# Layer normalisations of a two-layer decoder: one pass of statistics for two of them, another one placed in the next batch's attention

**Profiler page.** The page is one execution under the profiler, slowest core; times in us unless marked ns, Lnnn a source line. Parts: engine busy times, 40 slices in busy tenths (PEclk is TensorE's granted clock), DMA queues, the critical chain, the costliest instruction groups (busy, mean ns, idle before and its releaser), DMA issues.

```text
span 1866.5 us, 24130 instructions
## 1 busy us (share of the span) xinstructions
PE 1645.4 (88%) x9156; PEld 980.8 (53%) x9156; DVE 1370.8 (73%) x2243; ACT 809.3 (43%) x1363; POOL 842.6 (45%) x543
## 2 busy tenths in 40 slices
PE   3998888999997787899998878899999887889988
PEld 2446636445446545544545644654554564465455
DVE  4895686786886688688696679678779567867854
ACT  3442382443543274344452437344454245614421
POOL 2554361664563244266455224246555432416640
PEclk9999958999999899899999989899999998989999
DMA  8000220010001210001000220000100022000000
GB/s 348 1 1 1 85 62 13 1 68 12 1 1 59 55 35 1 19 1 68 12 1 1 80 45 23 19 1 1 68 12 1 1 80 57 12 6 1 1 1 6
DMA packets 30554, 58.92 MB, mean 32 GB/s; under 512 B 19233, under 2 KB 24105, under 8 KB 27880
## 3 DMA queue, kind: packets, MB, share of 16 engines
q1 hardware_dynamic: 29848, 56.61, 9.1%
q0 software_dynamic: 592, 0.77, 0.2%
HBM read 45.84 MB, written 11.53 MB: 31 GB/s over the span
## 4 chain that ended last, share of the span: by engine, by line
PE 70%; DVE 16%; ACT 5%; issue 3%; POOL 2%; DMA 1%; SPq 1%; DVEq 0%; ACTq 0%; POOLq 0%
PE ps L533 66%; ACT arena L1149 2%; DVE negm L1515 2%; PE ps L647 2%; PE ps L836 1%; DVE x L1420 1%; DVE arena L1464 1%; POOL rstd L434 1%; DVE arena L1388 1%; DMA arena_r<-k_scratch 1%; DVE stats L1190 1%; DVE over_sum L1305 1%; ACT arena L1063 1%; DVE arena L1454 1%; DVE negm L1385 1%
## 5 line engine op out<-in xcount | busy, mean ns | idle before, releaser
L456 POOL TENSOR_TENSOR arena<-arena 128x1024 f32<-128x1024 f32 x224 | 544.1, 2429 | 413.1 <-ACT arena L1063 394.7
L533 PE MATMUL ps<-arena_r 64*128 64x512 f32 (+3 forms) x2744 | 553.3, 434 | 41.5 <-DMA arena_r<-k_scratch 26.6
L1063 ACT ACTIVATE arena<-ps 128x1024 f32<-128x1024 f32 (+1 forms) x288 | 294.9, 1024 | 370.7 <-PE ps L533 370.7
L533 PEld LDWEIGHTS ps<-arena_r 64*128 64x128 f32 (+2 forms) x2744 | 260.7, 188 | 332.5 <-issue 141.2
L1297 DVE TENSOR_REDUCE minus_max<-ps 128x2 f32<-128x1024 f32 x224 | 269.4, 1203 | 111.1 <-PE ps L533 111.0
L533 PE MATMUL ps<-arena 128*64 128x512 f32 (+1 forms) x1152 | 297.8, 614 | 0.0
L1305 DVE RECIPROCAL over_sum<-ps 128x256 f32<-128x256 f32 x128 | 221.6, 1740 | 91.0 <-PE ps L533 91.0
L1149 ACT ACTIVATE arena<-ps,negm 128x512 f32<-128x512 f32 x256 | 174.3, 702 | 100.1 <-DVE negm L1515 100.1
L1515 DVE TENSOR_REDUCE negm<-ps 128x1 f32<-128x512 f32 x256 | 166.1, 678 | 52.2 <-PE ps L533 52.1
L503 POOL TENSOR_TENSOR arena<-arena,ident 128x512 f32<-128x512 f32 x64 | 81.3, 1271 | 207.4 <-ACT arena L1149 149.6
L434 POOL TENSOR_TENSOR rstd<-veps,neg_half 128x2 f32<-128x2 f32 (+1 forms) x52 | 35.3, 693 | 224.7 <-DVE veps L1199 224.7
(11 more groups left out here) (238 smaller groups left out, 2315.5 us busy)
## 6 DMA issues: line engine op xcount, KB each, us to landing
att_w<-w_scratch SPq DMA_DIRECT2D x7, 3072.0 KB, 10.3
arena_r<-q_scratch SPq DMA_DIRECT2D x16, 256.0 KB
arena_r<-k_scratch SPq DMA_DIRECT2D x32, 128.0 KB
w_scratch<-arena SPq DMA_DIRECT2D x1, 3072.0 KB, 15.3
w_scratch<-att_w SPq DMA_DIRECT2D x1, 3072.0 KB, 21.9
att_wo<-woA_dram SPq DMA_DIRECT2D x4, 512.0 KB, 3.4
att_wo<-woE_dram SPq DMA_DIRECT2D x4, 512.0 KB, 11.9
q_scratch<-arena SPq DMA_DIRECT2D x8, 192.0 KB, 2.8
```

The source lines that it names most:

```text
L456: nc.gpsimd.tensor_tensor(acc[p % 2][0:r], first[0:r], pt[(nk * p + k) % SLOTS][0:r], ALU.add).then_inc(s["padd"], 1)
L533: return pe.matmul(out, lhsT, rhs, start=start, stop=stop, skip_group_check=True)
L1063: nc.scalar.activation(pt[i % SLOTS][0:n].rearrange("p (hh t) -> p hh t", hh=2), ps[0:n, 0:2, :], ACT.Exp).then_inc(s["prob"], 1)
```

**Starting point.**

- median of 3 runs: 1872.54 us (1868.45 to 1877.65)
- profiled execution: 1867.81 us, span 1866.5 us
- TensorE (PE) busy: 1645.4 us, 88%
- VectorE (DVE) busy: 1370.8 us, 73%
- ScalarE (ACT) busy: 809.3 us, 43%
- GpSimd (POOL) busy: 842.6 us, 45%
- granted clock of TensorE: 0.946 of full speed
- chain that ended last: PE 70%, DVE 16%, ACT 5%, issue 3%, POOL 2%

**Reference program.**

```python
def _layernorm(x, axis=-1, eps=1e-05):
    m = jnp.mean(x, axis=axis, keepdims=True)
    v = jnp.var(x, axis=axis, keepdims=True)
    return (x - m) / jnp.sqrt(v + eps)
...
    x = _layernorm(x + _L0_attn_ref(x, ...), axis=-1)                # norm 1: 16 heads of 64
    x = _layernorm(x + _L0_xattn_ref(x, ctx_1024, ...), axis=-1)     # norm 2: 16 heads of 8
    x = _layernorm(x + _L0_ffn_ref(x, ...), axis=-1)                 # norm 3: 8 experts
    x = _layernorm(x + _L1_attn_ref(x, ...), axis=-1)                # norm 4: diagonal attention
    x = _layernorm(x + _L1_xattn_ref(ctx_1024, x, ...), axis=-1)     # norm 6; inside, x and ctx
    x = _layernorm(x + _L1_ffn_ref(x, ...), axis=-1)                 #   are normalised once more
    return x
...
# _L1_xattn_ref(x=ctx, latents=x): its own normalisations, with rsqrt(v + 1e-05) * w + b
        xn = _layernorm(x, ln1_w, ln1_b)          # norm 0: the context
        ln = _layernorm(latents, ln2_w, ln2_b)    # norm 5: the output of norm 4
        kv_input = jnp.concatenate([xn, ln], axis=-2)
```

**Change tried.** Norm 5 has the input of norm 4 only: the mean of a normalised row is zero and its variance v/(v + eps), so both come from one pass of statistics over `res`. `x0` (normalised twice) is made first, with the root of v(1 + eps) + eps²; `x1` (normalised once) is made after the keys are split. TensorE's idle products go from 16 and 11 to 14 and none. Norm 6 of batch b - 1 takes its statistics in pair 1 of A of batch b and is applied in pair 2; the context's norm takes them in pair 3 and is applied in pair 4. GpSimd's roots, its clearing of `v_m` and its copies into it stand after its additions of pairs 1, 3 and 4. After the last batch norm 6 stays where it was.

```diff
 # GpSimd
-                inverse_roots(b, 0)
-                if b:
-                    pool.wait_ge(att["E"]["resid"], past(att["E"]["resid"]))
-                nc.gpsimd.memset(v_m, 0.0).then_inc(B_["vzero"], 1)
...
                 for p in range(PAIRS):
                     add_probs(att["A"], TT, p)
+                    if p == 1 and b:
+                        batch[0] = b - 1
+                        inverse_roots(b - 1, 6)
+                        batch[0] = b
+                    if p == 3:
+                        inverse_roots(b, 0)
+                        if b:
+                            pool.wait_ge(att["E"]["resid"], past(att["E"]["resid"]))
+                        nc.gpsimd.memset(v_m, 0.0).then_inc(B_["vzero"], 1)
+                    if p == 4:
+                        pool.wait_ge(B_["vzero"], past(B_["vzero"]) + 1)
+                        pool.wait_ge(B_["v"], past(B_["v"]) + 1)
+                        for l in range(4):
+                            ins = nc.gpsimd.tensor_copy(v_m[0:CTX, 4 * l:4 * l + 4, DB * l:DB * l + DB],
+                                                        v_b[:, TH * l:TH * l + TH].rearrange("p (g d) -> p g d", g=4))
+                        ins.then_inc(B_["vm"], 1)
...
-                inverse_roots(b, 4)
+                inverse_roots(b, 4, veps5, rstd5)
                 inverse_roots(b, 5)
                 for p in range(PAIRS):
                     add_probs(att["E"], TT + 1, p)
-                inverse_roots(b, 6)
+            inverse_roots(b, 6)
 # TensorE
-                stay_warm(16, 5)
+                stay_warm(14, 5)
                 pe.wait_ge(xn_ok, past(xn_ok) + normed(0))
                 pe.transpose(OB[:, 0:CTX], cz[0:CTX, :], ident[0:CTX, 0:CTX]).then_inc(xt_mm, 1)
-                transpose_x(b, 5, x0, 11, 5)
+                transpose_x(b, 4, x0, 0, 5)
 # VectorE
+            def norm_of_norm(src, once, twice):
+
+                norm_stats(src, mv, veps, None, P, HALVES)
+                for h in HALVES:
+                    v.tensor_scalar(veps5[:, h], mv[:, h, 1], 1.0 + EPS, EPS * EPS, ALU.mult, ALU.add).then_inc(var_ok, 1)
+                for h in HALVES:
+                    v.tensor_scalar(veps[:, h], mv[:, h, 1], EPS, None, ALU.add).then_inc(var_ok, 1)
+                apply_norm(4, src, twice, root=rstd5)
...
+                    if nk == TT and p == 1 and b:
+                        dve.wait_ge(att["E"]["resid"], past(att["E"]["resid"]))
+                        batch[0] = b - 1
+                        norm_stats(res, mv, veps, var_ok, P, HALVES)
+                        batch[0] = b
+                    if nk == TT and p == 2 and b:
+                        batch[0] = b - 1
+                        apply_norm(6, res, x6)
+                        batch[0] = b
+                        dve.wait_ge(loaded, past(loaded))
+                    if nk == TT and p == 3:
+                        norm_stats(context, mv, veps, var_ok, CTX, [slice(0, 1)])
+                    if nk == TT and p == 4:
+                        apply_norm(0, context, cz[:].rearrange("p (o d) -> p o d", o=1), CTX, 1)
                     if p >= 1 and nk == TT:
                         reciprocal(p - 1, 0)
-                    elif nk == TT:
+                    if p == 0 and nk == TT:
                         small_heads_kv(b)
-                        if b:
-                            dve.wait_ge(loaded, past(loaded))
-                        norm(b, 0, c_in[:].rearrange("p (o d) -> p o d", o=1), cz[:].rearrange("p (o d) -> p o d", o=1), CTX, 1)
...
-                norm(b, 4, res, x1)
-                dve.wait_ge(xn_ok, past(xn_ok) + normed(4))
-                norm(b, 5, x1, x0)
+                norm_of_norm(res, x1, x0)
...
                 x_lo(b, 4, key32[:], KPAD)
                 if b:
                     experts_norm()
+                apply_norm(5, res, x1)
                 begin_attention(att["E"])
                 attention(b, "E", TT + 1)
                 ins = v.tensor_tensor(res[:], tiles(ps[:, 5, :]), x1[:], ALU.add)
                 ins.then_inc(att["E"]["resid"], 1)
-                dve.wait_ge(att["E"]["resid"], past(att["E"]["resid"]) + 1)
-                norm(b, 6, res, x6)
+            dve.wait_ge(att["E"]["resid"], past(att["E"]["resid"]) + 1)
+            norm(b, 6, res, x6)
```

More of the change, by code:

```diff
@@ L105, in build @@
         mv6, veps6, rstd6 = sb("mv6", [P, TT, 2]), sb("veps6", [P, TT]), sb("rstd6", [P, TT])
+        veps5, rstd5 = sb("veps5", [P, TT]), sb("rstd5", [P, TT])
         negm, sums, rec, diag = (sb(n, [P, TILES]) for n in ("negm", "sums", "rec", "diag"))
@@ L427, in _, with inverse_roots @@
         def _(pool):
-            def inverse_roots(b, k):
+            def inverse_roots(b, k, eps_var=veps, root=rstd):
                 for half in range(2 if k else 1):
@@ L433, in inverse_roots @@
                     pool.wait_ge(var_ok, past(var_ok) + half_normed(k, half))
-                    nc.gpsimd.tensor_tensor(rstd[0:rows, t], veps[0:rows, t], neg_half[0:rows, t], ALU.pow).then_inc(rstd_ok, 1)
+                    nc.gpsimd.tensor_tensor(root[0:rows, t], eps_var[0:rows, t], neg_half[0:rows, t], ALU.pow).then_inc(rstd_ok, 1)
             def expert_inverse_roots():
@@ L1170, in _ @@
             steps = [0]
+            context = c_in[:].rearrange("p (o d) -> p o d", o=1)
             rows = [P] * TT + [CTX]
@@ L1198, in norm_stats, with apply_norm @@
                     link(ins)
-                    v.tensor_scalar(eps_var[0:rows, h], mean_var[0:rows, h, 1], EPS, None, ALU.add).then_inc(ready, 1)
+                    if ready is not None:
+                        v.tensor_scalar(eps_var[0:rows, h], mean_var[0:rows, h, 1], EPS, None, ALU.add).then_inc(ready, 1)
             HALVES = [slice(0, 2), slice(2, 4)]
+            def apply_norm(k, src, dst, rows=P, n=TT, root=rstd):
+                for i, h in enumerate(HALVES if n == TT else [slice(0, n)]):
+                    dve.wait_ge(rstd_ok, past(rstd_ok) + half_normed(k, i))
+                    if k == 6 and i == 0 and batch[0]:
+                        dve.wait_ge(stored, past(stored))
+                    for t in range(h.start, h.stop):
+                        v.tensor_scalar(dst[0:rows, t, :], src[0:rows, t, :], mv[0:rows, t, 0:1], root[0:rows, t:t + 1],
+                                        ALU.subtract, ALU.mult).then_inc(xn_ok, 1)
             def norm(b, k, src, dst, rows=P, n=TT, beside=None):
-                halves = HALVES if n == TT else [slice(0, n)]
-                norm_stats(src, mv, veps, var_ok, rows, halves)
+                norm_stats(src, mv, veps, var_ok, rows, HALVES if n == TT else [slice(0, n)])
                 if beside is not None:
                     beside()
[L1209 to L1215, removed]
+                apply_norm(k, src, dst, rows, n)
+            def norm_of_norm(src, once, twice):
[5 more added lines that the diff above has]
+                apply_norm(4, src, twice, root=rstd5)
             def experts_stats():
```

**Estimate beforehand.** Serial chains, not throughput, were taken to bound both changed places. From 1872.5 us, 12.4 us for the entry of the second attention and 4 us for the changes of batch gave about 1856 us, range 1848 to 1865.

**Effect.** Change in run time: -1.3%.

The changed kernel takes 1846.76 us (median of 4 runs, 1844.87 to 1847.35) against 1871.51 us for the kernel before: ratio 0.9871, 95% interval 0.9856 to 0.9886. The profiled execution took 1846.80 us, 21.0 us less than that of before.

What follows compares the result with a forecast made beforehand.

Steps and rivals of the forecast that it cites:

- the price of a change of batch: At each of three changes of batch: 2.85 us of TensorE waits go, work comes back in pairs, net 1.3 us.
- the first place: Entry of the second attention: removing one of two normalisation passes saves 3.1 us per batch, 12.4 us in four.
- the second: Changes of batch: moving the sixth normalisation and context steps into pairs 1 to 4 saves 4 us in all.
- One pass of statistics instead of two: Entry of the second attention: takes out 3.3 us, less some 0.2 us, so 3.1 us per batch.
- an aggregation that now comes earlier: Entry of the second attention: the second half's aggregation stands ahead of the first root, costing some 0.2 us.
- the 14 idle products: On TensorE at the entry of the second attention: they end before the new x0 does.
- The x1 output: Moved to where VectorE has to wait for the key products; charged nothing.
- TensorE's waits at the change of batch: TensorE stands 1.84 and 1.01 us for row maxima VectorE takes late; both go at three changes, 2.85 us each.
- The payback in the pairs: Pairs 1 to 4: statistics fit idleness, the 1.28 us x6 output delays maxima, context steps cost little; net gain 1.3 us.
- VectorE full: In pairs 1 to 4 VectorE is busy for 13.40 of 14 us, so moved work costs time there.
- the strongest way to a slower kernel: VectorE waits for roots, 2.5 us at seven places, and pays moved work fully; about 1882 us, chance of slower 0.03.
- The waits for GpSimd's roots in pairs 2 and 4: VectorE reaches them before GpSimd finishes its additions, losing 2.5 us at each of seven places.

**Why the direction was right and the gain too small.**

The main cause of the gain is that two serial chains no longer hold TensorE: 12.3 us between the diagonal attention and the second attention, and 9.5 us at the three changes of batch, 21.8 of the 22.1 us between the spans of the two profiled executions (1866.5 and 1844.4 us). That the two places make up nearly all of it is in part luck: the stages that were not changed differ as well, the diagonal stage by 6.8 us less and the second attention by 5.9 us more over the four batches, and cancel out.

**The step that failed is the price of a change of batch.** The forecast of 1856 us counted 12.4 us for the first place and 4 us for the second, 1.3 us at each of three changes; the time is 1846.76 us, just under the range of 1848 to 1865. The first place measured 12.3 us, as forecast. The second measured 9.5 us, 3.0 to 3.4 us at each change: about 2.5 us of the excess are waits and payback that were sized wrong, about 3 us are products behind waits that no longer run at half clock (1.6 us at the first change, 1.4 us in the last projections of the first attention), a term that the forecast did not have. The other 3 us of the gain lie in neither place: the median of the kernel before, 1871.51 us, was 3.7 us above the execution that was traced, and where it lost them no trace shows. With the 21.8 us of the two places alone the time would have been 1849.7 us, inside the range.

**One pass of statistics instead of two: right.** It was forecast to take 3.3 us out of each batch, less 0.2 us for an aggregation that now comes earlier, so 3.1 us. The stretch from the residual to the scaled keys went from 7.81 to 4.74 us, in every batch, and with this part alone in the kernel it was 4.74 to 4.76 us as well. Nothing was lost to the 14 idle products: behind them TensorE still waits 0.21 us for the new x0. The x1 output, placed behind the keys, cost nothing: the stretch that follows kept its 8.1 to 8.5 us.

**TensorE's waits at the change of batch: 2.85 us forecast, 3.4 us measured.** From the residual of the second attention to the first division by the sums in the next batch it took 25.3 us (at two changes of three) and takes 21.9 us. The sum had taken only the two waits that the timeline names on TensorE; the other 0.55 us are not pinned to one wait.

**The payback in the pairs: 1.55 us forecast, 1.3 us measured.** The moved work was to cost that much of the 2.85 us again, in the pairs of heads that now hold it. The statistics fit into VectorE's idle time in pair 1, as forecast; the x6 output made one pair last 13.48 in place of 12.43 us, 1.05 us; the context's output cost 0.2 us.

**The term that was missing is TensorE's granted clock.** The forecast valued the waits at their length alone. In the traces the clock falls from 1.00 to 0.50, the lower of its two levels (2.4 and 1.2 GHz), after TensorE has waited, and the products behind the wait then run slower. Over four traces each, kernels that keep the waits at the change of batch needed 25.3 us for the stretch above seven times and 26.8 to 27.4 us five times; kernels without them needed 21.9 us all twelve times. Busy time by stretch at the first change of batch of the kernel before, the length first, then TensorE's busy time, its granted clock third from the end:

```profile
460.00:461.00 1.00, 0.27 (x4) 0.00 (x0) 0.93 (x4) 0.69 (x1) 0.27 (x1) 1.00 0.00 0
461.00:462.00 1.00, 0.00 (x0) 0.00 (x0) 1.00 (x2) 0.33 (x1) 0.00 (x0) 0.84 0.00 0
462.00:463.00 1.00, 0.91 (x4) 0.47 (x6) 0.93 (x6) 0.00 (x0) 0.00 (x0) 0.50 0.00 0
```

The same over 13 us at this change, with a fall, and at the second, without one:

```profile
457.00:470.00 13.00, 10.88 (x52) 4.96 (x50) 8.47 (x26) 3.07 (x3) 7.43 (x10) 0.74 0.12 40
908.00:921.00 13.00, 9.86 (x58) 5.17 (x57) 9.73 (x27) 4.51 (x5) 7.51 (x10) 1.00 0.12 42
```

The end of the first attention shows the same. There TensorE waits 3.11 us in both kernels; before, and then after, at the third change of batch, eight products behind that wait:

```profile
1468.96 2.07 PE L533 MATMUL ps<-att_wo,res 128*128 128x128 f32 x8 [3.11 <-DVE res L1310]
```

```profile
1455.74 1.26 PE L540 MATMUL ps<-att_wo,res 128*128 128x128 f32 x8 [3.11 <-DVE res L1331]
```

From the last division to the residual it took 2.86 us in 12 of 16 batches of the kernels with the waits at the change, and in 2 of 16 of those without; at full clock it is 1.94 us. That is up to 0.9 us more per batch. The wait itself is the same there, so why the fall comes later or not at all is open. The waits at the change are not shown to be the reason: the first batch, which has no change ahead of it, has the 2.86 us in all four traces of the one kind and in none of the other. And a fall that comes later still costs: in the kernel after the clock falls at 1457 us, to 0.50, and the stage that follows takes 41.02 us, where it took 40.04.

**The rest is the same clock, at other places.** Stages with the same instructions differ by 3 to 4 us between the kernels (the second attention of the third batch 154.57 us at a mean clock of 0.95, and 150.59 us at 0.98), and they had other lengths in an execution with 20 idle products ahead of the first attention (154.57 became 150.50 us in the third batch, 150.72 became 154.50 us in the second). This hides or doubles gains: the single pass of statistics alone saved 12.2 us in its place and 5.2 us in the time, the moved work alone 9.8 us and 12.5 us. With 10 idle products in the 2.43 us in which TensorE waits for the split keys, the clock stayed at 1.00 there and the changed kernel took 1828.82 us, 18 us less. Without these products a second attention of 154.5 us was traced four times in 12 with the single pass of statistics and never in 12 with two passes, so the lengths are not shown to be independent of the change.

The Trainium skill, page "TensorE: Matmul & The Clock Gate", section "What's actually happening", says that a gate passes half or all of the clock's pulses, depending on how busy the engine has been of late, and that what it looks at runs freely and does not restart with the kernel. The traces agree: levels of 0.50 and 1.00, falls behind waits, and falls at other places in an execution that began later; that the later beginning did it is not shown.

**VectorE full: not what it seemed.** It was busy for 13.40 of 14 us in the pairs, and the strongest way to a slower kernel was built on that. (Its 1882 us cannot be added up exactly: with its own terms at three changes the sum is about 1881 us.) But the division by the sums, which mostly takes 2.8 to 2.9 us, lasts that long where an addition of GpSimd has just begun, and ends 0.5 us behind it. At 1420.41 us in the kernel after the two begin together; there the division took 0.68 us, and the addition 2.94 us in place of 2.38. The two additions, first beside the division of 2.89 us at 1369.44:

```profile
1369.41 2.38 POOL L457 TENSOR_TENSOR arena<-arena 128x1024 f32<-128x1024 f32 x1
...
1420.41 2.94 POOL L457 TENSOR_TENSOR arena<-arena 128x1024 f32<-128x1024 f32 x1
```

The next division still came after the usual 12.39 us. So about 2.2 us of the busy time of most pairs is VectorE being held. The waits for GpSimd's roots in pairs 2 and 4, feared at 2.5 us each, cost nothing at the third change: the roots ended at 1373.57 and 1398.61 us, and the outputs that need them began at 1374.59 and 1400.46.

The Trainium skill, page "SBUF — State Buffer", section "Who interferes with whom", says that a VectorE instruction with two inputs in SBUF contends with a GpSimd instruction that reads SBUF, and that the ports which the two share are an exclusive lock. The traces agree: 2.89 us against 0.68 for the division, and 2.94 against 2.38 for the addition.

**What to carry to other kernels.**

When a wait of TensorE goes, reckon its length and then look at the granted clock behind it; the products that run at half clock there are part of its price, and the cheapest test is idle products in the wait. Judge a change of this size by the lengths of its own stretches in the trace: here the time of one part alone was off by 7 us of 12, and in its trace the clock was lower in stages that nobody had touched. An engine that the windows show as full may be held by another one; compare the shortest instance of the same instruction, and see what the other engine does beside it.

**What the runs showed of the hardware that was not expected.**

A wait of 2.43 us, behind four transposes in 1.26 us, went with a fall in each batch: in the second batch the granted clock was 0.61 on average over the 10 us behind it although TensorE was busy all the time again, and filling the wait was worth 18 us in one kernel and 11.6 us in the other. A wait of 3.11 us at the end of the first attention was not followed by slower products in every batch. Repeated runs of one kernel spread with the mean clock: ten runs with the single pass of statistics alone went from 1856.57 us at 0.945 to 1870.26 us at 0.937.
